# Attention and expert kernel: the experts' layer-norm statistics of 12 blocks placed one unit earlier

### Which function is being tuned?

```python
h = _layernorm(x, axis=-1) * (1 + ca) + sa
x = x + ga * _L0_attn_ref(h, wq, wk, wv, wo)
h = _layernorm(x, axis=-1) * (1 + cb) + sb        # the experts' norm
x = x + gb * _L0_ffn_ref(h, gate_w, w1, w2, w3, sw1, sw2, sw3, expert_bias)

def _layernorm(x, axis=-1, eps=1e-05):
    m = jnp.mean(x, axis=axis, keepdims=True)
    v = jnp.var(x, axis=axis, keepdims=True)
    return (x - m) / jnp.sqrt(v + eps)
```

### What does the change do?

The three `stats` jobs, the `root` and the `rstd` leave the last head's first unit and stand at places 18, 20, 22, 25 and 28 of the unit before it. The three `norm` jobs move from places 18, 22 and 26 of the last head's first unit to its places 2, 10 and 14. The places of `turn`, `logits`, `gate` and `weights` stay.

```diff
+BEFORE_LAST_PLACES = {18: [("stats", 0)], 20: [("stats", 1)], 22: [("stats", 2)], 25: [("root", 0)], 28: [("rstd", 0)]}
 LAST_HEAD_PLACES = (
-    {5: [("stats", 0)], 9: [("stats", 1)], 13: [("stats", 2)], 15: [("root", 0)], 17: [("rstd", 0)],
-     18: [("norm", 0)], 22: [("norm", 1)], 26: [("norm", 2)], 27: [("turn", 0), ("turn", 1)], 31: [("turn", 2)]},
+    {2: [("norm", 0)], 10: [("norm", 1)], 14: [("norm", 2)],
+     27: [("turn", 0), ("turn", 1)], 31: [("turn", 2)]},
     {3: [("logits", 0)], 4: [("gate", 0)], 19: [("weights", 0), ("weights", 1), ("weights", 2)]},
 )
...
+    if before_last:
+        for place, jobs in BEFORE_LAST_PLACES.items():
+            places[place] += jobs
...
-                                     last_head=final_head)
+                                     last_head=final_head, before_last=last and p == 0 and half == 1)
```

More of the change, by code:

```diff
@@ L78, in chunk_of, with side_jobs @@
     return half * 8 + pair * 2 + odd
-def side_jobs(half, sums=True, project=True, pairs=True, early=True, last_head=False):
+def side_jobs(half, sums=True, project=True, pairs=True, early=True, last_head=False, before_last=False):
     places = [[] for _ in range(4 * PAIRS)]
```

### Where does the old version spend its time?

How to read it: one execution, slowest core, us unless ns; L and a number is a source line. 1 busy time by engine, 2 the same in 40 slices (tenths; PEclk the granted TensorE clock), 3 DMA queues, 4 the chain that set the end, 5 groups by cost and what they waited for, 6 DMA issues and landing times.

```text
span 1332.5 us, 22008 instructions
## 1 busy us (share of the span) xinstructions
PE 1311.6 (98%) x8720; PEld 694.7 (52%) x8720; DVE 893.8 (67%) x1024; ACT 864.7 (65%) x1052; POOL 1175.0 (88%) x537
## 2 busy tenths in 40 slices
PE   7999999999999999999999999999999999999998
PEld 5555545454545545554555555454545455454565
DVE  5767667676766676676767676766767676734654
ACT  6676766666767667676767666666767676674331
POOL 2399999999999999999999999999999999979443
PEclk9899999999999999999999999999999999999999
DMA  8010202020100102020201002020202010004231
GB/s 208 7 42 1 49 1 49 1 48 1 40 10 8 41 2 48 1 49 1 48 1 32 17 1 48 2 48 1 49 1 48 1 32 18 1 1 64 71 97 56
DMA packets 31960, 41.53 MB, mean 31 GB/s; under 512 B 4298, under 2 KB 15186, under 8 KB 31858
## 3 DMA queue, kind: packets, MB, share of 16 engines
q1 hardware_dynamic: 31714, 40.13, 12.6%
q10 hardware_dynamic: 144, 0.00, 0.0%
HBM read 13.70 MB, written 1.11 MB: 11 GB/s over the span
## 4 chain that ended last, share of the span: by engine, by line
PE 94%; DVE 3%; ACT 2%; issue 0%; DMA 0%; SPq 0%; ACTq 0%; DVEq 0%
PE ps L1254 36%; PE ps L1177 13%; PE ps L1230 9%; PE ps L1236 9%; PE ps L1233 9%; PE ps L1154 4%; PE ps L450 2%; PE ps L1280 2%; PE ps L464 2%; PE ps L1158 2%; PE ps L465 2%; PE ps L1267 2%; PE ps L1242 1%; DVE peak_parts L975 1%; DVE ps L1001 0%
## 5 line engine op out<-in xcount | busy, mean ns | idle before, releaser
L818 ACT ACTIVATE probs<-ps 128x1024 f32<-128x1024 f32 x512 | 498.6, 1032 | 78.0 <-PE ps L1236 73.4
L975 DVE TENSOR_REDUCE peak_parts<-ps 128x2 f32<-128x1024 f32 x297 | 362.1, 1223 | 243.7 <-PE ps L1177 242.0
L1254 PE MATMUL ps<-probs,v_sb 128*64 128x512 f32 x2048 | 522.8, 606 | 0.0
L903 POOL TENSOR_TENSOR acc<-acc,probs 128x1024 f32<-128x1024 f32 x192 | 458.9, 2390 | 32.9 <-ACT probs L818 31.2
L903 POOL TENSOR_TENSOR acc_odd<-acc_odd,probs 128x1024 f32<-128x1024 f32 x192 | 459.7, 2394 | 0.0
L760 ACT COPY peak_copy<-ps 128x1024 f32<-128x1024 f32 x215 | 218.6, 1017 | 247.5 <-PE ps L1177 169.5
L985 DVE TENSOR_REDUCE peak_parts<-peak_copy 128x2 f32<-128x1024 f32 x215 | 260.6, 1212 | 34.1 <-ACT peak_copy L760 34.1
L1254 PEld LDWEIGHTS ps<-probs,v_sb 128*64 128x64 f32 x2048 | 123.9, 136 | 157.4 <-issue 116.9
L1230 PE MATMUL ps<-q_hi,d_hi 64*128 64x512 f32 x512 | 202.3, 395 | 2.2 <-ACT probs L818 2.2
L1230 PE MATMUL ps<-q_hi,d_swap_hi 64*128 64x512 f32 x512 | 202.2, 395 | 0.0
L1236 PE MATMUL ps<-q_hi,d_swap_lo 64*128 64x512 f32 x512 | 201.2, 393 | 0.0
(11 more groups left out here) (161 smaller groups left out, 1495.9 us busy)
## 6 DMA issues: line engine op xcount, KB each, us to landing
k_swap_hi<-k_hi SPq DMA_DIRECT2D x64, 128.0 KB, 2.3
d_swap_hi<-d_hi SPq DMA_DIRECT2D x64, 128.0 KB, 2.3
d_swap_lo<-d_lo SPq DMA_DIRECT2D x64, 128.0 KB, 2.3
q_hi<-weights_dram SPq DMA_DIRECT2D x8, 256.0 KB, 3.3
q_lo<-weights_dram SPq DMA_DIRECT2D x8, 256.0 KB, 3.3
k_hi<-weights_dram SPq DMA_DIRECT2D x8, 256.0 KB, 3.2
k_swap_hi<-weights_dram SPq DMA_DIRECT2D x8, 256.0 KB, 3.1
probs<-in_L_ffn_w_dram SPq DMA_DIRECT2D x2, 512.0 KB, 5.3
```

What stands on the lines that cost most here:

```text
L818: act.activation(probs[:, kt % PROBS, :], ps[:, 2 * place:2 * place + 2, :].rearrange("p a b -> p (a b)"), ACT.Exp, scale=SCALE).then_inc( ...
L903: pool.tensor_tensor(total, total, probs[:, kt % PROBS, :], ALU.add).then_inc(added, 1)
L975: dve.tensor_reduce(peak_parts[:, :, i // STRETCHES, i % STRETCHES], ps[:, bank:bank + 2, :], AX.X, ALU.max).then_inc(peak_free, 1)
L1254: mm = pe.matmul(ps[at:at + HEAD_DIM, PV_BANK, :], v_sb[:, p, chunk_of(kt) * HEAD_DIM:(chunk_of(kt) + 1) * HEAD_DIM], probs[:, kt % PROBS, ...
```

### What were the times without the change?

| what | before |
|---|---|
| time, median of 3 (lowest, highest) | 1332.51 us (1332.23, 1333.54) |
| profiled execution, its own time | 1334.4 us |
| its span | 1332.5 us |
| PE (TensorE) busy | 1311.6 us (98%) |
| POOL (GpSimd) busy | 1175.0 us (88%) |
| DVE (VectorE) busy | 893.8 us (67%) |
| ACT (ScalarE) busy | 864.7 us (65%) |
| mean granted TensorE clock | 0.996 |
| two of the norm's activations, `x_in` L498, on the chain at 1173.02 us | 0.85 us |

### Faster or slower?

The edit hardly moved the run time (-0.14%).

| what | before | after |
|---|---|---|
| time, median of 20 runs each (lowest, highest) | 1332.27 us (1330.78, 1334.06) | 1330.88 us (1328.15, 1332.31) |
| ratio after/before | | 0.9986, 95% interval 0.998 to 0.9992 |
| profiled execution, its own time | 1334.4 us | 1331.36 us |
| its span | 1332.5 us | 1329.5 us |
| PE busy | 1311.6 us | 1310.6 us (99%) |

The change makes the kernel 0.14% faster, 1.4 us by the medians, 1.1 to 2.7 us by the interval.

What follows compares the result with a forecast made beforehand. TensorE was taken to bound the kernel, with 5.7 us at most to win. Terms: -4.0 + 1.7 + 0.9 = -1.4 us, and -0.9 us for the clock, giving 1330.2 us, range 1327.6 to 1333.0.

Steps and rivals of the forecast that it cites:

- Most of the 4.0 us idle go: Last head's first unit: TensorE's idle mostly goes as statistics and root leave, counted as -4.0 us.
- A wait of 1.7 us in the earlier unit, for the last pair's reduction behind the statistics: Last unit but two: statistics delay VectorE's last pair's reduction, TensorE's next pair waits for it; 1.7 us lost.
- The root's table changes cost nothing in the earlier unit: Last unit but two: table changes delay ScalarE's exponentials, but TensorE uses them nearly 2 us later; nothing counted.
- The norms cost 0.9 us in the first half of their unit: Last head's first unit: norms come among ScalarE's copies of pairs, which has about 1 us free per step; 0.9 us lost.
- The fall of the clock vanishes a little more often than not, for 0.9 us: Stretch behind the last head's first unit: shorter idle lets TensorE's clock fall less often; -0.9 us of its 1.7.
- Nothing behind gains or loses of itself: Work behind the two changed units: order of the turns is unchanged, so nothing there gains of itself; no time counted.

Runs made afterwards that it cites:

- kernel before with short sums: Kernel before the change, with two of GpSimd's sums in the very last unit (ninth and tenth) cut to 8 of 1024 columns; 1331.95 us, ratio 0.9993.
- second trace of the kernel before: The kernel before, unchanged, run and traced once more for a second look at one execution; 1332.36 us, one run.

### Why was the prediction right, and where it was not?

The direction and the time came out as forecast: 1330.2 us with a range of 1327.6 to 1333.0, and 1330.88 us measured, 0.14% under before. The main cause is as forecast: in the last head's first unit TensorE was idle for 4.0 us, and 0.2 us are left, because the statistics and the root went away. It is shown by two kernels between before and after. A stretch over this unit and most of the one before it, between the same two of TensorE's instructions, takes 48.10 us in the kernel before. With the statistics alone moved it takes 47.67 us, with statistics, root and reciprocal moved 44.79 us, and with the norms moved too, which is the change, 45.26 us.

Step by step:

- **Most of the 4.0 us idle go.** Right, and too small. With the norms left where they were, the stretch falls by 3.3 us although a new wait of 1.5 us is in it, so 4.8 us went instead of at most 4.0. TensorE's idle time, with the clock, was taken for all that could be won, but its busy time, which is modelled, fell by 0.5 us as well (44.11 to 43.60 us over the stretch, for the same 282 matmuls). The root counted for more than the statistics: with the statistics alone moved, two waits of 1.17 and 1.46 us behind the root's table loads stayed, and the kernel took 1331.56 us (ratio 0.9996, 0.9987 to 1.0005).
- **A wait of 1.7 us in the earlier unit, for the last pair's reduction behind the statistics.** Right, 1.48 us. Taking it away does not win it: with the third group of statistics placed behind that reduction the wait was 0.33 us, but 1.01 us came at a later pair, and the stretch took the same 45.3 us.
- **The root's table changes cost nothing in the earlier unit.** Nearly right: loads of 1.28 us at 1141.40 and 1145.65 us, and no wait of TensorE for ScalarE there. TensorE's step of keys behind the second load takes 4.54 us, though, against 4.36 with root and reciprocal left in the later unit.
- **The norms cost 0.9 us in the first half of their unit.** The sign was right, the size too large: 0.47 us, by the kernel with the norms at their old places (44.79 us against 45.26).
- **The fall of the clock vanishes a little more often than not, for 0.9 us.** This is the step that failed. It was tied to the idle ahead of it, and with that idle nearly gone (0.2 us) the clock still fell, some 3 to 4 us earlier, as the logits did (3.4 us). Of five traces with the statistics in the earlier unit four show the fall, of three with the plan of before two do. The executions say the same: beside each other, the changed kernel with the third group later has a mean granted clock of 0.9972 and the kernel before 0.9970 (11 and 28 executions), the one with the norms at their old places 0.9963 and the kernel before 0.9966 (11 and 15). The 20 executions of the changed kernel itself have 0.9962. At 0.7 us for each 0.001, as the 28 of the kernel before show, that is an estimated 0.5 us lost against their 0.9970, not 0.9 us won.
- **Nothing behind gains or loses of itself.** Missed by 0.5 us, with one undisturbed trace of the kernel before to compare. GpSimd ends its last sums 9.4 us behind the experts' first product instead of about 8.9, and VectorE's products of two SBUF tensors are held up the longer: the stretch from the experts' first product to the last head's projection takes 23.2 us after and 22.7 before. With two of GpSimd's last sums cut to 8 columns it takes 21.25 us in both.

That the forecast time came so close is luck in part. Its sum for the two units was 4.0 - 1.7 - 0.9 = 1.4 us won, and they gave 4.8 - 1.5 - 0.5 = 2.8. Of the excess the experts' start took 0.5 us, which was put at nothing; the stretches together save 2.4 us. The 0.9 us expected of the clock did not come, and these 20 executions had a lower clock than others of the kernel before. So the medians differ by 1.4 us (interval 1.1 to 2.7), while executions of the two kernels at the same clock of 0.996 differ by 2.3 us.

What stays open: the chip on which the changed kernel's 20 executions ran is not on record, so whether their lower clock belongs to the change or to the chip is not shown; the two comparisons beside each other speak against the change. That the wait of 1.01 us with the third group later comes from two small operations of VectorE held up by GpSimd is read from the timeline and was not tried by taking them away.

### What carries over to other kernels?

Price a moved job at both ends: what it frees where it stood, and whether the engine that takes it has that much idle ahead of the next thing that others wait for. A side job that needs another activation table costs the loads and the lag that they hand to the work queued behind them; it belongs where ScalarE's results are used late. Before explaining a difference between two traces, trace the same kernel twice: here 1.2 us in each of two neighbouring stretches, in opposite directions, were the first trace's own. Before comparing medians that differ by a tenth of a per cent, sort the executions by their granted clock.

### What did the runs show of the hardware?

**VectorE behind GpSimd.** The same small operation, `shift_ln` L523 on 12 elements (L519 in the kernel before), took 0.17 us in the kernel before, where GpSimd stood idle, and 2.32 us after, beside a sum of 2.39 us that had begun at 1144.32 us. Products of two SBUF tensors took 0.69 us alone and 2.07 us beside a sum at the experts' start. Longer durations like these make up nearly all of the 9.3 us by which VectorE is busier in the trace after than in the first trace of the kernel before: 2.6 us in the two operations on `shift_ln`, 2.0 in one of the gating's products, and 4.6 in the products of the experts' start, of which the first two take 2.39 and 2.87 us instead of 0.78 and 1.78. How late GpSimd is decides it: where its last sum ends 8.5, 8.9 and 9.4 us behind the experts' first product, the stretch from that product to the last head's projection takes 21.5, 22.7 and 23.2 us, and 21.25 us where it ends after 5.8 us. The Trainium skill, page "SBUF — State Buffer", section "Who interferes with whom", states that a VectorE instruction with two SBUF inputs contends with a GpSimd instruction that reads SBUF, and that VectorE in a two-port mode (open to `tensor_scalar`) does, the later one being blocked until the first ends. By that rule, the traces agree for the products and for L523, and also that an operation with one PSUM and one SBUF input (0.69 us beside a sum) goes free.

**The clock behind small matmuls.** Windows of 2 us of the kernel after, behind 24 matmuls of 8 columns that begin at 1188.71 us, and then a window of the kernel before with short sums behind the same work:

```profile
1188.00:1190.00 2.00, 2.00 (x16) 1.29 (x12) 0.00 (x0) 0.00 (x0) 1.92 (x2) 1.00 0.00 0
1190.00:1192.00 2.00, 2.00 (x16) 1.98 (x18) 0.00 (x0) 0.24 (x2) 2.00 (x2) 0.81 0.00 0
1192.00:1194.00 2.00, 2.00 (x12) 1.46 (x10) 1.82 (x3) 1.15 (x3) 1.01 (x1) 0.50 0.02 4
1194.00:1196.00 2.00, 2.00 (x12) 0.53 (x8) 1.97 (x3) 1.39 (x2) 0.28 (x1) 0.84 0.00 0
```

```profile
1190.00:1200.00 10.00, 10.00 (x67) 5.58 (x66) 7.17 (x7) 4.60 (x6) 7.81 (x4) 1.00 0.00 1
```

In the first the granted clock goes to the lower level, 1.2 GHz, and comes back within 6 us, with TensorE busy throughout; in the second it stays at 2.4 GHz. From the logits to the experts' first product this makes 32.96 us with the fall (second trace of the kernel before) and 31.45 without (the kernel before with short sums), 1.5 us. What decides between the two no run here shows. Another such fall lies between 40 and 60 us: 0.83 in the first traces of before and after, 1.00 in the second of before. The second projection of values in the last unit but two starts at 1133.88 us in the first trace of before and at 1131.86 us in the second, which puts that fall at about 2 us, an estimate from these two starts. The falls are a good part of the spread between executions of one kernel: 28 of the kernel before take 1331.1 us on average at a mean granted clock of 0.999 and 1333.7 us at 0.995.
